# A gated cross-attention block with routed experts on one core: the last gather pass of the output, and how the output tiles are stored

### Which function is being tuned?

```python
# _L0_xattn_ref: eight-bit smooth-quantised gated linears per batch; x is (4, 512, 512)
x = x + tanh(g_xattn[0]) * _L0_xattn_ref(_layernorm(x), fside_BxS2xS2_0, ctx_1024)
# the feed-forward part, on 2048 tokens of 512, 16 experts, hidden size 352, TOP_K = 4
scores = sigmoid(einsum('ed,btd->bte', gate_w, x)) + gate_b
weights, indices = top_k(scores, 4); weights = weights / weights.sum(-1)
shared_out = silu(x @ w1_shared) * (x @ w3_shared) @ w2_shared
h3 = silu((x @ w1_routed[e]) * (x @ w3_routed[e]))          # for each chosen expert e
routed_out = sum over the 4 chosen e of weight[e] * (h3 @ w2_routed[e])
x = x + tanh(g_ffn[0]) * (shared_out + routed_out)           # the input of this part is _layernorm(x)
```

### What was edited?

The last gather pass adds into `acc` for all sixteen tiles. The buffer `landing`, its semaphores and VectorE's eight adds are gone. ScalarE's queue stores the even tiles and SyncE's queue the odd ones; each store waits for the four gathers of its tile.

```diff
-        landing = sb("landing", [P, TT // 2, D], F32, at=raw_at)
...
-            for t in range(TT // 2, TT):
-                sp.wait_ge(s["row_added"], t - TT // 2 + 1)
+            for t in range(1, TT, 2):
+                sp.wait_ge(tile_gathered[t], 16 * TOPK)
                 sp.dma_start(out_rows[t], acc_tile(t)).then_inc(s["out_stored"], 16)
...
-            for k in range(TOPK - 1):
+            for k in range(TOPK):
                 add_rows(k)
-            add_rows(TOPK - 1, range(TT // 2))
-            for i in range(TT // 2):
-                j = (TT // 2 + i) * TOPK + TOPK - 1
-                g.indirect_dma_start(
-                    out=landing[:, i, :], out_offset=None, in_=expert_out,
-                    in_offset=bass.IndirectOffsetOnAxis(ap=out_row[:, j:j + 1], axis=0)).then_inc(
-                        row_landed[i], 16)
...
-            for t in range(TT // 2):
+            for t in range(0, TT, 2):
                 act.wait_ge(tile_gathered[t], 16 * TOPK)
                 act.dma_start(out_rows[t], acc_tile(t)).then_inc(s["out_stored"], 16)
...
-            for i in range(TT // 2):
-                t = TT // 2 + i
-                dve.wait_ge(row_landed[i], 16)
-                dve.wait_ge(tile_gathered[t], 16 * (TOPK - 1))
-                v.tensor_tensor(acc_tile(t), acc_tile(t), landing[:, i, :], ALU.add).then_inc(
-                    s["row_added"], 1)
```

More of the change, by code:

```diff
@@ L113, in flamingo_moe @@
         ring = sb("ring", [P, 3 * SLOT], F32R)
-        raw_at = place[0]
         raw13 = sb("raw13", [P, KC, 2, H], F32)
@@ L331, in flamingo_moe @@
         tile_gathered = [sem(f"s_tile_gathered{i}") for i in range(TT)]
-        row_landed = [sem(f"s_row_landed{i}") for i in range(TT // 2)]
-        s["row_added"] = sem("s_row_added")
-        landing = sb("landing", [P, TT // 2, D], F32, at=raw_at)
-        assert TT // 2 <= KC * 2 * H // D + len(HC)
         def xn2_row(b, r):
```

### What did one profiled run look like?

The page is one execution under the profiler, slowest core; times in us unless marked ns, Lnnn a source line. Parts: engine busy times, 40 slices in busy tenths (PEclk is TensorE's granted clock), DMA queues, the critical chain, the costliest instruction groups (busy, mean ns, idle before and its releaser), DMA issues.

```text
span 860.2 us, 17115 instructions
## 1 busy us (share of the span) xinstructions
PE 778.4 (90%) x4685; PEld 696.8 (81%) x4694; DVE 454.6 (53%) x911; ACT 302.5 (35%) x586; POOL 521.4 (61%) x377
## 2 busy tenths in 40 slices
PE   4778879988888869999999999999999999999994
PEld 3655667666566759999999999999999999999993
DVE  5998778889865833333333433334333343333334
ACT  1537247358433123233323333233332333323330
POOL 1313667485758689370388557185886288888481
PEclk9898999999889999999999999999999999999998
DMA  8456394499215335543255555255565255999898
GB/s 294 126 182 222 111 334 156 158 352 356 67 43 193 139 102 177 186 145 106 76 186 186 176 175 177 84 187 175 167 187 183 86 175 129 210 222 224 196 204 285
DMA packets 68347, 153.56 MB, mean 179 GB/s; under 512 B 6720, under 2 KB 8768, under 8 KB 68320
## 3 DMA queue, kind: packets, MB, share of 16 engines
q0 software_dynamic: 23888, 70.86, 30.2%
q1 hardware_dynamic: 32768, 59.03, 20.4%
q10 hardware_dynamic: 11664, 23.33, 7.4%
HBM read 85.43 MB, written 67.76 MB: 178 GB/s over the span
## 4 chain that ended last, share of the span: by engine, by line
PE 69%; DVE 18%; ACT 4%; DMA 2%; issue 2%; POOL 2%; ACTq 2%; SPq 0%; DVEq 0%
PE bank L738 37%; PE bank L755 20%; PE bank L1197 4%; PE bank L746 3%; DVE amax L1683 2%; POOL dispatched L572 2%; PE bank L868 2%; ACTq L1356 1%; PE bank L763 1%; DVE row_max L1727 1%; DVE xa L1724 1%; DMA wa<-in_fside_BxS2xS_dram 1%; DVE q_scale L1715 1%; DMA wa<-in_ctx_dram 1%; DVE ratio L1700 1%
## 5 line engine op out<-in xcount | busy, mean ns | idle before, releaser
L738 PE MATMUL bank<-ring,xr_hi 128*128 x1264 | 261.3, 328 | 3.2 <-DVE xr_lo L2132 3.2
L738 PEld LDWEIGHTS bank<-ring,xr_hi 128*128 128x128 f32 x1264 | 210.5, 188 | 10.3 <-issue 3.7
L755 PE MATMUL bank<-ring,ht_hi 112*128 (+1 forms) x570 | 180.1, 397 | 4.1 <-ACT spare L1348 2.8
L738 PE MATMUL bank<-ring,xr_lo 128*128 x632 | 152.5, 322 | 0.0
L512 POOL CAST ring<-raw 128x1408 fp32r<-128x1408 f32 x34 | 46.3, 1360 | 138.8 <-PE bank L738 119.2
L1253 ACT ACTIVATE ht_hi<-bank 128x384 fp32r<-128x384 f32 x95 | 46.7, 491 | 231.4 <-PE bank L746 227.5
L755 PEld LDWEIGHTS bank<-ring,ht_hi 112*128 112x128 f32 x570 | 104.0, 188 | 22.7 <-issue 5.2
L2141 DVE TENSOR_TENSOR ht_lo<-bank,ht_hi 128x384 fp32r<-128x384 f32 x79 | 44.0, 557 | 147.2 <-ACT ht_hi L1253 147.2
L2157 DVE TENSOR_SCALAR y_out<-bank,tile_weight 128x512 f32<-128x512 f32 x79 | 59.3, 751 | 103.5 <-PE bank L755 103.5
L514 POOL TENSOR_TENSOR ring<-raw,ring 128x1408 fp32r<-128x1408 f32 x34 | 110.4, 3247 | 2.8
L755 PE MATMUL bank<-ring,ht_lo 112*128 (+3 forms) x285 | 111.9, 392 | 0.0
(11 more groups left out here) (229 smaller groups left out, 1138.6 us busy)
## 6 DMA issues: line engine op xcount, KB each, us to landing
raw<-in_L_ffn_w_routed_dram POOLq DMA_DIRECT2D x32, 704.0 KB, 5.9
x_in<-dispatched SPq DMA_DIRECT2D x79, 264.0 KB, 2.7
expert_out<-zero_rows ACTq DMA_DIRECT2D x9, 2304.0 KB, 14.6
expert_out<-y_out SPq DMA_DIRECT2D x79, 256.0 KB, 2.0
raw<-in_L_ffn_w_routed_dram POOLq DMA_DIRECT2D x16, 448.0 KB, 4.3
dispatched<-zero_rows SPq DMA_DIRECT2D x1, 4224.0 KB, 29.4
acc<-in_x_dram SPq DMA_DIRECT2D x4, 1024.0 KB, 11.5
raw<-in_L_ffn_w_routed_dram POOLq DMA_DIRECT2D x16, 256.0 KB, 4.3
```

Source lines behind the costliest of these rows:

```text
L738: last = mm(outs[m], half[:, c * P:(c + 1) * P], ring13(w, slot_at, c, m), start=(c == 0 and half is x_hi and w == HI13), stop=(c == KC - ...
L755: last = mm(into[:, :], half[0:size, c * P:(c + 1) * P], ring2(w, slot_at, c), start=(n == 0), stop=(n == 8))
```

### How long did it take before?

| what | value |
| --- | --- |
| time, median of 3 runs | 860.25 us |
| the profiled execution: its own time | 861.86 us |
| the profiled execution: its span | 860.2 us |
| TensorE busy, share of the span | 778.4 us, 90% |
| VectorE busy | 454.6 us, 53% |
| GpSimd busy | 521.4 us, 61% |
| last matmul ends | about 849.7 us |
| VectorE's 8 adds of `landing` (L2183) | start 850.5 to 854.7 us, 683 ns each |
| adding gather of the last pass, issue to landing | 5.5 / 5.8 / 6.9 us (min, median, max) |
| gather into `landing`, issue to landing | 4.5 / 5.4 / 6.9 us |
| output store on ScalarE's queue, issue to landing | 2.1 / 3.1 / 4.0 us |
| output store on SyncE's queue, issue to landing | 3.0 / 3.1 / 3.8 us |

### Faster or slower?

Change in run time: +0.41%.

The changed kernel is slower: 865.6 us median of 10 runs (863.62 to 867.76) against 861.68 us for the kernel before, run beside it (10 runs, 859.46 to 863.93), a ratio of 1.0041 with a 95% interval of 1.0029 to 1.0053. By the ratio that is about 861.68 x 0.0041 = 3.5 us; the two medians lie 3.9 us apart. The profiled execution took 866.22 us, and its span is 864.6 us against 860.2 us.

A forecast was written before the change was run, and what follows sets the result against it. The prediction took the kernel's end to be bound by DMA: 860.25 us plus 1.9 us for gathers left among the stores, less 0.2 us for earlier issue, gave 861.9 us, range 859.8 to 864.0.

The forecast's parts named there:

- VectorE's adds hide behind the stores: At the output stores: VectorE's eight adds feed stores that would queue for the DMA engines anyway, so removing them shortens nothing.
- About 0.2 us from the earlier issue: At SyncE's first store: issued at most some 0.3 us earlier, into a full queue; about 0.2 us taken off.
- Cost of the leftover gathers, 1.8 to 2.0 us: Among the output stores: 1.2 to 1.4 gathers' worth, at 1.45 us per gather, pushes the stores back 1.8 to 2.0 us.
- after 847.7 us: From about 847.7 us to the end: the DMA engines have no room (share 1.03, 380 GB/s); leftover gathers counted from here.
- The way to a slower end that the prediction named: At the stores: they and adding gathers delay each other, three gathers unfinished, tile 14 blocks ScalarE's queue; 863.8 us.
- 860.25 us: Whole kernel before the change: the starting time to which the prediction added 1.9 us and from which it took 0.2 us.

### Why was the prediction wrong?

The forecast was 861.9 us, 0.2% longer and within 0.3%, with a range up to 864.0 us. Measured were 865.6 us and a ratio of 1.0041 (1.0029 to 1.0053). The direction of the sum was right and its size too small: the outcome fell under "slower", to which the prediction gave 0.33, and not under "no change", to which it gave 0.57.

**The main cause of the measured slowdown, and it was foreseen in kind.** The end of this kernel is bound by the DMA engines: the output stores keep all of them full for nearly all of the last 12 us, at 380 to 400 GB/s. The change turns eight gathers of the last pass from plain ones into adding ones. Each then costs the DMA engines about 1.6 us in place of 0.84 us (144 packets in place of 80, for the same bytes) and GpSimd starts one every 1.85 us in place of every 1.25 us. The last pass takes 25.7 us of all engines in place of 19.3 us. Part of the additional 6.4 us falls into idle time ahead of the stores; 3.2 us of gather work is left after ScalarE's last copy, where there was none, and the stretch from that copy to the end, called the tail here, grows from 14.06 to 16.55 us. This is 2.5 us of the 3.5 us.

The runs that separate this from its rivals: with all gathers adding but the stores in their old order the tail is 16.50 us, so the order is not the cause. With the plain gathers kept and only issued at the adding pace it is 15.05 us, so about 1.0 of the 2.5 us comes with lateness alone, and the remaining 1.5 us only with the costlier gathers. With twelve tiles added and four plain it is 14.25 us: half of the extra work costs almost nothing, because the idle time takes it up. With the last gathers of tiles 8 to 15 left out of the changed kernel it is 14.10 us. Each of these tails is read from one execution.

**That VectorE's adds hide behind the stores: right.** With them gone and no gather in flight, the tail was 14.10 us against 14.06 us. Their removal gave back nothing.

**"About 0.2 us from the earlier issue": wrong, and it was taken off the sum.** The prediction let the stores gain 0.2 us because SyncE no longer waits for VectorE's adds. SyncE issues its first store 1.16 us after `y_out` starts on VectorE (851.77 to 852.93), against 1.38 us before (849.86 to 851.24). But it goes into full DMA engines, as the prediction itself said, and the tail did not shorten by it.

**Cost of the leftover gathers, 1.8 to 2.0 us: right in amount, wrong in its unit.** The prediction counted 1.2 to 1.4 gathers as left after 847.7 us, from where the DMA engines of the kernel before are full. After the point of the changed kernel that answers to it (849.61 us) 185 packets, or 1.3 gathers, were left, and took 1.83 us. But a gather was taken as 128 packets, one for each row; an adding one has 144. More than that, the prediction saw the change to the gathers only as a later issue and never asked what a landing gather costs. That it is cheaper stood in the same trace: 1792 packets over sixteen gathers, eight of each kind, cannot come out with 144 each.

**The step that failed for the tail** is where the sum began to count: "after 847.7 us". Up to that moment the stores were taken to be free of the gathers. But in the 1.56 us between ScalarE's last copy and 847.7 us the stores had already done 0.68 us of all engines' work. In the changed kernel the gathers hold 87.6% of the engines in that stretch and the stores have moved 2 packets. The right sum is 1.83 + 0.68 = 2.5 us, against 1.9 - 0.2 = 1.7 us in the prediction, and 2.49 us were measured. That they agree so closely is partly luck: all engines' time for the stores themselves reads 0.900 x 14.06 = 12.7 us before and 0.752 x 16.55 = 12.4 us after. The tail alone would have given +0.29%, just inside the 0.3% that the prediction named.

**The way to a slower end that the prediction named** gave 863.8 us: three gathers unfinished when the stores begin, stores and gathers holding each other up, and tile 14 blocking ScalarE's queue. The first two came true. The gathers issued at 843.25, 845.10 and 846.95 us landed at 849.3, 851.1 and 853.8 us, after the stores began at 848.07 us. The third did not, since tile 14's gather had landed 4 us before its store was issued at 855.1 us. That its 3.5 us over 860.25 us equal the measured 3.5 us is partly luck, since the tail holds only 2.5 of them.

**The remaining microsecond is not explained by the tail.** The ratio stands for 3.5 us, the tail for 2.5. In the profiled pair 1.91 us arise before the first expert tile, which TensorE starts at 314.1 and 316.0 us, in a stage whose instructions the change does not touch. The kernels that start it late are those with the lower mean clock, and part of that is time that TensorE's clock spent at its lower level (1.2 GHz, a granted clock of 0.5) ahead of the start:

| kernel | first expert tile, us | time at the lower level before it, us | mean granted clock of the run |
| --- | --- | --- | --- |
| landing rows at the adding pace | 313.2 | 34.1 | 0.976 |
| before | 314.1 | 34.1 | 0.977 |
| all add, old order of stores | 314.6 | 37.5 | 0.973 |
| twelve add, four land | 315.2 | 34.1 | 0.973 |
| changed | 316.0 | 37.5 | 0.970 |
| changed, eight gathers left out | 316.1 | 41.0 | 0.970 |

A stretch in which the levels differ, of the kernel before and then of the changed one (the clock is the third number from the end):

```profile
100.00:200.00 100.00, 86.67 (x581) 73.20 (x583) 83.58 (x179) 51.69 (x104) 66.58 (x60) 0.98 0.71 258
```

```profile
100.00:200.00 100.00, 85.56 (x559) 72.30 (x561) 81.06 (x174) 49.78 (x101) 64.41 (x59) 0.95 0.70 250
```

From 330 to 850 us the clock is at 1.00 in all six. Among runs with a mean clock of 0.970 to 0.973, the median span is 863.9 us for the changed kernel (7 runs) and 861.1 us for the kernel before (12 runs), 2.8 us apart, close to the tail's 2.5 us. So the rest goes with the clock of the early stages. That the clock causes it is not shown: the starts at 313.2, 314.1 and 315.2 us have the same 34.1 us, and 3.4 us more at half speed, as the changed kernel has, cost TensorE at most 1.7 of the 1.91 us. The changed kernel drew the low clock more often (0.973 or less in 9 of its 10 runs, against 12 of 27 of the kernel before); whether by chance or because of something in the program was not settled.

**The absolute time** missed its range for one more reason: it started from 860.25 us, the median of 3 runs, where 10 runs gave 861.68 us and 27 runs 861.85 us. That is 1.4 to 1.6 us of the 3.7 us between 861.9 and 865.6. Of the others, 0.8 us are the tail's (2.5 in place of 1.7), and the rest, 1.3 to 1.5 us, is left open above.

### What carries over to other kernels?

Where the end of a kernel is a queue of stores on full DMA engines, as here, an engine's add that feeds them can be free, and a gather that adds as it lands is not: price both kinds of gather by their queue's share of the DMA engines, packets and all, not by bytes. Count moved work from the first store packet on, including the head start of the stores in a stretch that is only partly busy. Idle time ahead of the stores absorbs extra DMA work up to a point and not beyond it, so half of such a change can cost almost nothing (0.2 us) while the whole costs 2.5 us. And where two kernels differ by 0.4%, read the tails and the clocks of their runs too: up to 2.9 us lay between the starts of a stage that no kernel here had changed.

### What did the runs show of the hardware?

A gather of 128 rows of 2 KB that adds into SBUF took 144 packets and about 1.6 us of all 16 DMA engines; the plain one of the same rows took 80 packets and 0.84 us. This was not expected, since both move 256 KB. The number of packets is not the price by itself: an output store of 256 KB also took 144 packets, and 0.402 x 14.06 / 8 = 0.71 us of all engines. The eight stores of ScalarE's queue, in the tail of the kernel before:

```profile
q10 hardware_dynamic: 1152, 2.10, 40.2%
```

On GpSimd the two kinds of gather issue in 1.54 and 0.95 us.

The Trainium skill, page "DMA: Bandwidth & Descriptors", section "Rules for kernel authors", says that an accumulating DMA reads its destination and writes it later. The traces show the larger price of such a DMA (1.6 against 0.84 us) and its larger number of packets; no run here shows whether the read of the destination is the reason.

While gathers had most of the engines, stores on a hardware queue started late. Before, the first store packets came 0.9 us after the mark and 123 were taken by 1.56 us after it. In the changed kernel 2 were taken by then, against 117 of the gathers. In the next 1.49 us the stores had 104 packets and the gathers 88, so the uneven sharing was one of the start alone.
